# Two recurrence layers of a four-layer block: from one pass over 512 tokens each to two passes over 256

**Profiler page.** The page is one execution under the profiler, slowest core; times in us unless marked ns, Lnnn a source line. Parts: engine busy times, 40 slices in busy tenths (PEclk is TensorE's granted clock), DMA queues, the critical chain, the costliest instruction groups (busy, mean ns, idle before and its releaser), DMA issues. The chain is left out here.

```text
span 1031.4 us, 10357 instructions; the slowest of 8 cores (1022.4 to 1031.4 us)
## 1 busy us (share of the span) xinstructions
PE 867.2 (84%) x3648; PEld 417.4 (40%) x3648; DVE 611.4 (59%) x1022; ACT 325.0 (32%) x697; POOL 307.3 (30%) x271
## 2 busy tenths in 40 slices
PE   4888989939888878699998798977769799888798
PEld 2455555413333332344433233332334434434486
DVE  2488888554489889432243789888240254766432
ACT  1498988212112331112021123221012113334242
POOL 0011000143457465212243556556021101232000
PEclk9899999969889796599999879775679898998899
DMA  6463000050000041022210000201012340000120
GB/s 201 92 154 82 2 1 1 1 183 23 0 1 0 1 163 41 1 79 82 82 42 0 0 1 1 88 36 40 1 41 69 92 157 1 2 1 2 62 85 38
DMA packets 12180, 50.14 MB, mean 49 GB/s; under 512 B 2432, under 2 KB 4736, under 8 KB 7424
## 3 DMA queue, kind: packets, MB, share of 16 engines
q1 hardware_dynamic: 11552, 46.31, 14.5%
q10 hardware_dynamic: 576, 3.16, 1.0%
HBM read 46.98 MB, written 2.49 MB: 48 GB/s over the span
## 5 line engine op out<-in xcount | busy, mean ns | idle before, releaser
L1231 POOL TENSOR_TENSOR rw_S<-rw_S,rw_recept 128x512 f32<-128x512 f32 x128 | 149.2, 1178 | 115.7 <-DVE rw_S L958 90.2
L879 PE MATMUL psum<-rw_xm,weights 128*128 128x512 f32 x320 | 168.1, 679 | 10.8 <-POOL rw_xm L1271 6.0
L958 DVE TENSOR_TENSOR_SCAN rw_S<-rw_decay,rw_s,psum 128x512 f32<-128x512 f32 x128 | 158.4, 1269 | 2.3
L879 PEld LDWEIGHTS psum<-rw_xm,weights 128*128 128x128 f32 x320 | 68.5, 220 | 107.2 <-issue 105.0
L453 ACT ACTIVATE l_p<-l_nz,l_nmax 128x512 f32<-128x512 f32 x128 | 91.3, 716 | 28.2 <-DVE l_nmax L398 27.9
L271 PE MATMUL psum<-ident,l_p 128*128 128x128 f32 x512 | 81.6, 284 | 14.7 <-ACT l_pT L445 13.4
L952 DVE TENSOR_TENSOR psum<-psum,rw_key 128x1024 f32<-128x1024 f32 x64 | 77.7, 1214 | 25.3 <-PE psum L802 25.3
L802 PE MATMUL psum<-rw_value_parts,pick 32*128 32x512 f32 x256 | 51.1, 509 | 43.7 <-DVE rw_S L958 43.7
L398 DVE CUSTOM_DVE_ANT_0 l_nz<-psum,l_mask 128x512 f32<-128x512 f32 x128 | 82.8, 683 | 4.4 <-PE psum L280 3.8
L271 PEld LDWEIGHTS psum<-ident,l_p 128*128 128x128 f32 x512 | 61.2, 144 | 53.9 <-ACT l_pT L445 32.6
L1730 DVE CUSTOM_DVE_ANT_0 l_nz<-psum,l_mb 128x512 f32<-128x512 f32 x64 | 41.3, 687 | 48.2 <-PE psum L1549 48.0
(11 more groups left out here) (224 smaller groups left out, 1329.7 us busy)
## 6 DMA issues: line engine op xcount, KB each, us to landing
weights<-in_rw_w SPq DMA_DIRECT2D x16, 1024.0 KB, 5.9
l_m<-in_l_m SPq DMA_DIRECT2D x4, 1024.0 KB, 16.5
l_m<-in_l_m SPq DMA_DIRECT2D x8, 512.0 KB, 3.7
weights<-in_l_wk SPq DMA_DIRECT2D x2, 1024.0 KB, 6.3
weights<-in_l_wv SPq DMA_DIRECT2D x2, 1024.0 KB, 5.3
q_parts<-l_parts SPq DMA_DIRECT2D x4, 384.0 KB, 2.8
l_qs<-q_parts SPq DMA_DIRECT2D x4, 384.0 KB, 4.6
l_cT<-in_cT ACTq DMA_DIRECT2D x1, 1024.0 KB, 5.6
```

Source lines behind the costliest of these rows:

```text
L879: mm = pe_.matmul(ps, weight[:, k, m * P:(m + 1) * P], x[:, k, :], start=k == 0, stop=k == CT - 1)
L958: dve_.tensor_tensor_scan(S[:, T % SLOTS, 1:L + 1], decay_[:, g % DECAYS, :], bank[pair % 2 * 2 + T % 2], s0[:, g, j:j + 1], ALU.mult, ALU ...
L1231: pool_.tensor_tensor(S[:, T % SLOTS, 0:L], S[:, T % SLOTS, 0:L], recept[:, g, :], ALU.mult).then_inc(sem["rS_ready"], 1)
```

**Starting point.**

| what | value |
|---|---|
| median of 3 runs | 1044.14 us |
| the profiled execution: its time, its span | 1032.69 us, 1031.4 us |
| spans of the 8 cores | 1022.4 to 1031.4 us |
| granted TensorE clock, mean of each core | 0.870 to 0.876 |
| TensorE busy | 867.2 us (84%), 3648 instructions |
| VectorE busy | 611.4 us (59%), 1022 instructions |
| ScalarE busy | 325.0 us (32%), 697 instructions |
| GpSimd busy | 307.3 us (30%), 271 instructions |

**Task.**

```python
xa = _ln(x, ln1_w, ln1_b)
sx = jnp.concatenate([state[:, i0 + 1][:, None], xa[:, :-1]], axis=1) - xa
t = jnp.tanh((xa + sx * maa_x) @ maa_w1).reshape(B, L, 5, -1)       # 5 mixers of rank 32
m = jnp.einsum('blfd,fdc->blfc', t, maa_w2)
xw, xk, xv, xr, xg = (xa + sx * (maa_f + m[:, :, f]) for f in range(5))
w = jnp.exp(-jnp.exp(time_decay + jnp.tanh(xw @ decay_w1) @ decay_w2))
r, k, v, g = xr @ Wr.T, xk @ Wk.T, xv @ Wv.T, silu(xg @ Wg.T)
def step(s, inp):                                                    # over the 512 tokens
    k_l, v_l, w_l, r_l = inp
    a = k_l[..., :, None] * v_l[..., None, :]
    out = jnp.einsum('bhs,bhst->bht', r_l, faaaa * a + s)
    return a + w_l[..., None] * s, out
y = group_norm_of_16(outs) * gn_w + gn_b
x = x + y * g @ Wo.T
xc = _ln(x, ln2_w, ln2_b); sxc = shift(xc) - xc
rr = sigmoid((xc + sxc * fmaa_r) @ fWr.T)
x = x + rr * (square(relu((xc + sxc * fmaa_k) @ fWk.T)) @ fWv.T)
```

**Change tried.** Each recurrence layer is run as two units, tokens 0 to 255 and 256 to 511, so that there are four units. Every event of a unit has a time from a table, and one list sorted by these times orders all engines; the lead of the next unit and the back of the one before lie among the scans. The states at column 256 are kept in `carry` and start the second half. A step handles four value columns: one multiply of 128 x 1024 and four scans of 256 columns; GpSimd weighs two states with one instruction. The mixers use 32 rows in place of 128 padded ones. The root, Newton step and its turn are done once per unit for all four groups. SiLU and sigmoid are made of tanh, with VectorE taking the gate's product. Weights are loaded by a fixed plan in six slots (one of them in the context's buffer), and layer 3's latent values go to a slot.

```diff
-NREC = CT * RS
-SLOTS = 12
-WSLOTS = 4
+UNITS = [(item, r) for item in range(NL) for r in range(2)]
+NRING, RING0 = 3, 5
+HALF = L // 2
+QUADS = RS // 4
+RUNS = 5
+WSLOTS = 6
...
+def lead_events(u, t, stretch):
+    events = norm_events("front", u, 0) + at_pace(5.2, 0.8, [("xx", u, c) for c in range(CT)])
+    events += [(8.8, ("lora", u, 0)), (9.2, ("lora", u, 1))]
+    events += at_pace(11.0, 0.8, [("mix", u, f, c) for c in range(CT) for f in (DECAY, VALUE, KEY)])
+    events += [(20.6, ("rank", u))] + at_pace(20.7, 0.8, [("mix", u, f, c) for c in range(CT) for f in (RECEPT, GATE)])
+    events += at_pace(23.2, 1.6, [("decay", u, c) for c in range(CT)])
+    return [(t + at * stretch, e) for at, e in events]
+
+def scan_events(u, g, t):
+    beat = BEAT[u]
+    step = beat / QUADS
+    events = [(t + at * beat, e) for at, e in (
+        (-0.95, ("gemm", u, W_V, g)), (-0.86, ("split", u, g)), (-0.72, ("gemm", u, W_K, g)), (-0.45, ("gemm", u, W_R, g)),
+        (0.05, ("rk", u, g)), (0.12, ("coef", u, g)), (0.40, ("gemm", u, W_G, g)))]
...
+    for r in range(QUADS):
+        events += [(t + (r + at) * step, e) for at, e in (
+            (-1.1, ("begin", u, g, r)), (-0.90, ("fan", u, g, r)), (0.0, ("times", u, g, r)), (0.3, ("scan", u, g, r, 0)),
+            (0.65, ("scan", u, g, r, 1)), (0.66, ("weigh", u, g, r, 0)), (1.0, ("weigh", u, g, r, 1)))]
...
+def tail_events(u, t):
+    events = [(t, ("root", u)), (t + 3.0, ("newton", u)), (t + 4.0, ("turn_r", u))]
...
+def back_events(u, t, stretch):
...
+    events = at_pace(0.0, 4.0, gemms(W_O)) + norm_events("back", u, 8.0)
...
+LEAD_AT = {(0, 0): 0.0, (0, 1): 36.0, (1, 0): 184.0, (1, 1): 292.0}
+LEAD_STRETCH = {(0, 0): 1.0, (0, 1): 1.7, (1, 0): 1.1, (1, 1): 1.1}
+BEAT = {(0, 0): 20.0, (0, 1): 24.0, (1, 0): 24.0, (1, 1): 21.0}
+SCAN_AT = {(0, 0): 44.0, (0, 1): 126.0, (1, 0): 234.0, (1, 1): 342.0}
+BACK_STRETCH = {(0, 0): 1.1, (0, 1): 1.2, (1, 0): 1.2, (1, 1): 1.0}
+TAIL = 9.0
 def timeline():
     events = []
-    for item in range(ITEMS):
-        events += lead_units(item) + scan_events(item) + back_units(item)
-    return events
+    for u in UNITS:
+        events += lead_events(u, LEAD_AT[u], LEAD_STRETCH[u])
+        for g in range(CT):
+            events += scan_events(u, g, SCAN_AT[u] + g * BEAT[u])
+        end = SCAN_AT[u] + (CT + 0.32) * BEAT[u]
+        events += tail_events(u, end) + back_events(u, end + TAIL, BACK_STRETCH[u])
+    events += at_pace(6.0, 1.8, [("gemm", FIRST, w, m) for w in (W_LK, W_LV) for m in range(CT)])
+    return [e for _, e in sorted(events, key=lambda x: x[0])]
...
+            def fan(e):
+                _, u, g, r = e
+                if quad_before(u, g, r, 2):
+                    pe_.wait_ge(sem["state_ready"], counts("state_ready", *quad_before(u, g, r, 2), 1))
...
+                for b in range(2):
+                    for part in range(2):
+                        for a in range(2):
+                            q = r % 2 * 2 + a
+                            rows = slice(32 * q, 32 * q + 32)
+                            mm = pe_.matmul(fanned(r, a)[:, b * HALF:(b + 1) * HALF], pick[rows, r // 2 * 2 + b, :],
+                                            value_parts[rows, place_of(u, g) % 2, part, :], start=part == 0, stop=part == 1)
...
+            def collect(e):
...
+                pe_.wait_ge(sem["weighed"], counts("weighed", u, g, r, 1))
+                for row in (r - 1, r):
+                    for q in range(4):
+                        slot = run(u, g, r - 1 + q // 2).start + 2 * (q % 2) + row % 2
+                        mm = pe_.matmul(y_bank(u, g)[32 * q:32 * q + 32, :], places[:, 24 - 8 * row:56 - 8 * row], S[:, slot, 0:HALF],
+                                        start=row == 0, stop=row == QUADS - 1)
...
             def mix(e):
...
-                    w, x = w2[:, 0, c * P:(c + 1) * P], ranks[:, f, :]
+                    rows = slice(f * DM, (f + 1) * DM)
+                    w, x = w2[rows, 0, c * P:(c + 1) * P], ranks[rows, :]
...
+            def times(e):
...
+                k = key[:, g, columns(u[1])].unsqueeze(1).broadcast_to([P, 4, HALF])
+                dve_.tensor_tensor(spread_, spread_, k, ALU.mult).then_inc(sem["kv_ready"], 1)
+
+            def scan(e):
...
+                for b in range(2):
+                    slot = run(u, g, r).start + 2 * p + b
+                    reached = dve_.tensor_tensor_scan(S[:, slot, 1:], decay_[:, g, columns(u[1])], fanned(r, p)[:, b * HALF:(b + 1) * HALF],
+                                                      begins(u, g, r)[:, p, b:b + 1], ALU.mult, ALU.add)
...
+            def weigh(e):
...
+                pool_.tensor_tensor(states, states, recept[:, g, columns(u[1])].unsqueeze(1).broadcast_to([P, 2, HALF]),
+                                    ALU.mult).then_inc(sem["weighed"], 1)
```

More of the change, by code:

```diff
@@ L521, in gemm_units @@
[L521 to L541, removed]
@@ new lines, with w_tile, tiles_of, at_pace @@
+LATE_SLOTS = {W_LK: 0, W_LQ: 1, W_LV: 2}
+OUT_SLOT, VALUES_SLOT = 4, 5
+def w_tile(of_context, ring, slot):
+    return of_context[:, 1, :, :] if slot == CONTEXT_SLOT else ring[:, slot - (slot > CONTEXT_SLOT), :, :]
+def tiles_of(w):
+    return HT if w in (W_O, W_FR, W_FV) else CT
+def at_pace(t, pace, events):
+    return [(t + i * pace, e) for i, e in enumerate(events)]
+def norm_events(where, u, t):
+    return (at_pace(t, 0.4, [(where, u, "stats", m) for m in range(HT)]) + [(t + 1.0, (where, u, "rsqrt", 0)), (t + 1.4, (where, u, "rsqrt", 1))]
+            + at_pace(t + 2.4, 0.4, [(where, u, "scale", m) for m in range(HT)])
+            + at_pace(t + 3.6, 0.8, [(where, u, "turn", c) for c in range(CT)]))
@@ L657, in __init__ @@
                 self.count("ring_mm", *e)
[L658 to L661, removed]
+                self.count("ring_dve" if taker(e) == DVE_TAKES else "ring_act", *e)
             if kind == "mix":
                 self.count(mixer(e[2]), *e)
[L664 to L679, removed]
+            elif kind == "gemm" and e[2] == W_FK:
+                self.count("squared", *e)
+            elif kind == "gemm" and e[2] == W_FV:
+                self.count("x_ready", *e)
+            elif kind == "gemm" and e[2] in (W_G, W_FR):
+                self.count("tanh_ready", *e)
     def count(self, signal, *step):
@@ new lines, in now, with past, y_bank, quad @@
+        def now(c, r):
+            return xa[:, c, r, 1:]
+        def past(c, r):
+            return xa[:, c, r, 0:HALF]
+        def y_bank(u, g):
+            return bank[4][:, 0:HALF]
+        def quad(u, g, r):
+            return place_of(u, g) * QUADS + r
+        def quad_before(u, g, r, steps):
+            n = quad(u, g, r) - steps
+            return (UNITS[n // (CT * QUADS)], n // QUADS % CT, n % QUADS) if n >= 0 else None
+        def run(u, g, r):
+            first = quad(u, g, r) % RUNS * 4
+            return slice(first, first + 4)
@@ L751, in rwkv, with load_of @@
         events = timeline()
         counts = Counts(events)
+        loads = w_loads()
         chain = Chain(dve_, sem["dve_step"])
         late_keys, context, late_values = (of_context[:, i, :, :] for i in range(3))
+        NCONST = NL + 2
+        def load_of(u, w):
+            k = next(i for i, (_, name, users, _) in enumerate(loads) if name == (u[0], w) and u in users)
+            slot = loads[k][0]
+            return slot, 16 * sum(1 for x in loads[:k + 1] if x[0] == slot)
         def sp():
@@ new lines, in centred, with var @@
+            def centred(e):
+                _, u, g = e
+                ps = ring_bank(e)
+                pe_.wait_ge(sem["y_summed"], counts("y_summed", u, g))
+                pe_.matmul(ps[:, 0:HALF], centre[:, :], value[:, g, columns(u[1])], start=True, stop=True).then_inc(sem["ring_mm"], 1)
+            def var(e):
+                _, u, g = e
+                ps = ring_bank(e)
+                pe_.wait_ge(sem["y_squared"], counts("y_squared", u, g))
+                for m in range(HT):
+                    mm = pe_.matmul(ps[:, m * HPT:(m + 1) * HPT], squared[:, place_of(u, g) % 2, m * P:(m + 1) * P], headrow[:, :],
+                                    start=True, stop=True)
+                mm.then_inc(sem["ring_mm"], 1)
@@ new lines, in turn_r, with spread @@
+            def turn_r(e):
+                ps = ring_bank(e)
+                pe_.wait_ge(sem["rstd_ready"], counts("rstd_ready", e[1]))
+                pe_.transpose(ps[0:CT * HT * HPT, 0:P], rstd[:, 3, :], ident[:, :]).then_inc(sem["ring_mm"], 1)
+            def spread(e):
+                _, u, g = e
+                ps = ring_bank(e)
+                pe_.wait_ge(sem["ring_act"], counts("ring_act", "turn_r", u))
+                pe_.wait_ge(sem["rowsel_made"], CT * HT)
+                for m in range(HT):
+                    mm = pe_.matmul(ps[:, m * P:(m + 1) * P], rowsel[:, g * HT + m, :], rT[:, :], start=True, stop=True)
@@ new lines, in dve @@
```

(105 more changed lines are left out.)

776 lines of the change are left out of this document (384 added, 392 removed).

**Effect.** The edit cost 11.1% of the run time.

The kernel after took 1155.4 us (median of 4 runs, 1153.6 to 1157.0) against 1049.2 us (4 runs of the kernel before beside it, 1035.0 to 1065.9); the ratio is 1.111, with a 95% interval of 1.102 to 1.120.

A forecast was written before the change was run, and what follows sets the result against it. TensorE was taken to bound the two recurrence layers: 418 + 15 = 433 us of full-clock work, over 0.83, is 523 us against about 599, saving 76. From near 1037 us this gives 961, stated as 965, range 930 to 1008.

The forecast's parts named there:

- What VectorE has to do: Two recurrence layers: VectorE's sum of 354 us grows to about 385 with added instructions and the gate's product; not the bound.
- What TensorE has to do: Two recurrence layers: 418 us of full-clock work plus some 15 us for finer pieces, 433 us; TensorE is the bound.
- Busy 92% at a clock of 0.9: Two recurrence layers: TensorE busy 92% at clock 0.9, between 0.76 to 0.82 of scans and 0.97 of dense products.
- The forecast bound: Two recurrence layers: TensorE's 433 us of full-clock work over clock and busy share, 433 / 0.83 = 523 us, saving 76.
- The lead and the back halve: First half's lead and last half's back: halved serial work, about 31 and 46 us, stays uncovered, counted in the 92%.
- The rest runs beside the scans: Recurrence layers: leading and closing work of one half runs beside the other half's scans, where TensorE and VectorE took turns.
- The way named for the other side: Recurrence layers: one late tile stalls the fixed list, clock stays 0.77; region 662 us, 1100 in all; slower 0.04.
- stalls through the ring: Fixed list ordering all engines: one late tile stalls everything behind it through the ring of three banks.

**Why the prediction was wrong.**

The forecast was 965 us (930 to 1008) with 0.90 on faster; measured were 1155.4 us. The main cause: the serial leads and backs, cut in half, keep far more than half of their time, and the kernel now runs four of them instead of two. With the four half units one behind the other, everything but the scans took 435 to 448 us instead of 303; overlap with the scans gave back less than this cost.

**What VectorE has to do: right.** About 385 us in the two layers was forecast for it, 391 was measured, scans of 256 columns included (174.4 us for 256; 158.4 for 128 of 512).

**What TensorE has to do: nearly right.** Forecast were 433 us of full-clock work, that is busy time times granted clock; 560.5 us busy at a mean clock of 0.79 is 443.

**"Busy 92% at a clock of 0.9": wrong, and this is the term of the sum that failed.** It took for granted that interleaved halves would fill the engines. Measured are 560.5 of 718 us, 78%, at 0.79. The forecast bound of 433 / 0.83 = 523 us became 443 / (0.78 x 0.79) = 718. Beside the kernel before, the 119 us are about 23 of work, 32 of clock and 64 of idle TensorE.

**"The lead and the back halve": wrong, and this is why that term failed.** The uncovered first lead and last back were put at 31 and 46 us, inside the 92%. In the kernel after they took 79 and 60 us; of the 79, 28 were products of the context, which used to lie elsewhere, and 14 the wait for their weights, while the last back, with nothing moved into it, kept 60 of 92 us. With the four half units run one behind the other (and the gate's SiLU on ScalarE, to keep its waits out) the scan stages summed to 290 us, as before (296), but all the rest to 435 us on the fastest core and 448 on the slowest, instead of 303. Between two scan stages, tail, back and next lead took 99 to 102 us for 256 tokens (fastest core), against 121 us for 512 without the context's products. That order took 1192 us (one run; its cores 1155 to 1191 us) against 1034 to 1041 us for the kernel before beside it. Of the 133 to 145 us more, by busy time and clock of the stages, about 27 are TensorE work, 42 to 54 lower clock, 65 idle time.

The idle part is the hand-offs, the waits of TensorE while other engines prepare its next operand. They shrink less than the columns, and there are four units of them instead of two: moments to root to scaled rows, 5.3 us for 512 tokens and 4.4 for 256; shift and mix, 4.8 and 2.9 us; the root ahead of the read-out, 1.7 us for one group before and 3.3 for all four at once after. Before, the products of the context were laid into the holes around the turns (transposes) of two norms; after, they all lie in the first lead.

**"The rest runs beside the scans": the mechanism was right, the size not.** With the gate left on VectorE, the row of units took 1273.8 us and the interleaved list 1155.4: overlap returned 118 us. With the gate on ScalarE it returned 1192 to 1127, 65 us, or 41 by the fastest core of each (1155 and 1114 us). Backs alone among the scans gave 1184.0 us, leads alone 1214.7 (both with the gate on VectorE). That is less than the price of the four half units, 239 and 158 us by these two rows of units against 1035 us, so the sum is a loss.

**What the forecast left out: the gate's waits.** Its sum had the work of the gate's product on VectorE, 16 of 420 ns, but put its waits at nothing. VectorE takes its list in order, so it stood before these products for 55.8 us until TensorE's product and ScalarE's tanh were there, with scans behind. The SiLU put back on ScalarE alone gave 1126.9 us, 28 us less by the medians, 25 to 30 by the fastest core of each run, about 20 by the ratios to the kernel before; in the row of units the same edit gave 81 us, and the scan stages fell from about 95 to 72 us.

**The clock.** Extra products of the identity ahead of TensorE's waits, 64 us of work whose results are overwritten, raised the granted clock from 0.85 to 0.90, and the kernel took 1138.3 us: 17 us less by the medians and 17 to 19 by the fastest core of each run, though the intervals of the two ratios to the kernel before overlap (1.098 to 1.108 and 1.102 to 1.120). So the clock depends on the holes and is a part of the loss; how large a part was not measured apart from the idle time. Together with the gate's edit it gave 1123.3 us on the slowest core, hardly less than the gate's edit alone (1126.9 us), but 1091 to 1093 us on the fastest, where the gate's edit alone gave 1111 to 1114 us and the kernel after 1140: there the two gains add. In the row of units the same products raised the clock to 0.90 and took the kernel to 1147 us, yet the stretches between the scans stayed at 99 to 100 us, because the products themselves are some 16 us of work in each. Without them such a stretch of 99 to 102 us was about 56 us of full-clock work, 19 of lower clock and 25 idle; half of the kernel before's, less the context's products, would be 49, 6 and 6. The Trainium skill, in "TensorE: Matmul & The Clock Gate", section "What's actually happening", says that "activity releases the throttle"; these two runs agree, 0.85 to 0.90 with more activity and no more useful work.

**The way named for the other side** (one fixed list, stalls through the ring, clock 0.77, busy 85%, 1100 us in all) had the direction and nearly the clock (0.79), but got a chance of 0.04; its mechanism, stalls through the ring of banks, was not tried by itself. That TensorE and VectorE each waited for the other in the kernel before was read as room to be filled. Half of a serial chain was priced at half its time without a look at which of its parts were fixed.

Not settled: with the gate put back some 94 us remain (1126.9 against 1032.6 us of the kernel before beside it). Later centring and later context products gave 1133.9 and 1137.4 us, some 20 less than the kernel after, with the gate as it was. The row of units has all other edits of the change in it, so its price is that of the halving with them: what share the 32-row mixers, the single root per unit, the steps of four columns and the plan of weights have was not tried alone, nor was any run made with the context's products put back into the later holes. For the clock this matters, as a stretch with many 32-row mixers showed a low clock with TensorE nearly always busy (last section).

**What to carry to other kernels.**

Before a serial chain is split to overlap it, price each hand-off in it as nearly fixed, and only columns as halved: here 121 us became about 100, not 60, and there were twice as many leads and backs. Then ask whether the overlap returns more than that. On engines that take one list in order, a cheap operation moved to the engine of the inner loop costs the wait for its inputs, not its 420 ns. And independent products that already cover the holes of a chain are likely worth keeping there (no run shows it alone): moved to the first free place, they left those holes open and brought a wait of 14 us for their own weights (a later place, with later centring, was about 20 us faster).

**What the runs showed of the hardware.**

- A scan of 512 columns takes 1269 ns in the mean (1275 in the median), one of 256 takes 729 (723): 170 to 190 ns of each are fixed (2 x 729 - 1269 = 189, 2 x 723 - 1275 = 171). Adds from PSUM have a like share, 680 to 690 ns for 512 columns and 423 for 256, so 156 to 166 ns.
- The Trainium skill, "VectorE: DVE Perf Modes", section on the TRN2 errata, gives (N + 151) / 0.96 for an fp32 add, 691 ns at 512 columns, and worked out for 256, as an estimate, 424 ns. The trace agrees, with 690 and 423 ns.
- TensorE's granted clock rose from 0.85 to 0.90 with products of no use ahead of waits. But it was 0.72 in a stretch of 36 us in which TensorE was busy 33.0 us, mostly mixers with 32 and 64 active rows and projections of 256 columns (the units in a row with the gate on ScalarE and the extra products, 766 to 802 us). The kernel before, with mixers padded to 128 rows, had 0.97 in a lead with TensorE busy 52.2 of 56 us. No run changed the rows alone, so the reason is open.
